# A graph-attention kernel: one gate projection moved ahead of the fifth attention visit on TensorE, and one GpSimd product moved behind the previous graph's final sum

## The chip, the cores and the metric

The kernel runs on one core of a Trainium2 chip. The metric is device time in microseconds (us), the median of several executions. The engines are named as the profile names them: PE is TensorE (PEld its weight load), DVE is VectorE, ACT is ScalarE, POOL is GpSimd, SP is SyncE, which here only issues DMAs.

## What is computed

Four residual layers work on 16 graphs of 512 nodes and 384 features, x has shape (16, 512, 384). Layers 0, 2 and 3 are graph attention (GAT) with 12 heads of 32 features; layer 1 is masked multi-head attention (MHA). The part that matters here, for each graph:

```
h    = maximum(layernorm(x), 0)
hw   = h @ W                          # 12 heads of 32
th   = tanh(hw)
attn = leaky(th @ w_src + (th @ w_dst).T)     # slope 0.2
attn = softmax(where(adj, attn, -999))
f    = elu(attn @ hw + b)
gate = sigmoid(h @ H_w.T + H_b)
x    = x + gate * f + (1 - gate) * h
```

## The kernel before

Every engine runs its own program, written out by hand, and the engines meet at semaphores. `program` holds one block for each engine. A GAT layer runs graph after graph; the unit is a **period** (`gat_periods` calls it): period i does the attention of graph i, everything that graph i+1 needs before its attention, the normalisation of graph i+2 and the finish of graph i-1. One call of `gat` covers layer 0 (16 graphs, so 16 periods), a second one layers 2 and 3 without a break (32 periods). In the last period of a call there is no next graph, so 15 + 31 = 46 periods prepare one. The MHA layer stands between the two calls and is not touched.

**The attention** of a graph is done in six visits (`VISITS`): for each of three groups of four heads, two halves of the source nodes. DVE (`weights`, L1031) makes 8 tiles of 128x512 of unnormalised attention weights per visit, `wts`, from the row factors `vb` (SBUF), a column factor `ucol` and the mask (converted to fp32 into four PSUM banks by ACT, `convert_mask`, L768). PE (`attend`, L502 and L505) multiplies them with the head values and sums the denominators. `wts` has two buffers, so `weights(v)` waits for `attend(v-2)`. The fifth visit is `attend(i, s, 4)`, called attend 4 here, and likewise weights 4.

**The tasks** of the next graph stand in the list `RING`, in the order in which PE does them between the visits: H0 to H3 (h @ W, 128 nodes each), HT0 to HT2 (transposes), D (the scores of source and target), Z0 to Z3 (h @ H_w.T, the gate projection), C (transposes of the scores), T0 to T2 (transposes of the graph after next). den, bk0, bk1 and bk2 turn the finished sums of the graph before back. Every task writes one of two PSUM banks in turn (`bank_of`: even and odd position in `RING`), and ACT empties it (`empty`, `empty_back`). A task waits until the task two places ahead of it has been emptied (`free_bank`): Z1 waits for Z0, Z2 for C, bk1 for H0. H and Z are 6 matmul records (L472), C is 4 transposes (L487), D is L482, T is L466, bk is L527.

**D and weights 4.** The task D gives the scores of graph i+1. On DVE stand, in this order: weights 2 and 3, `finish` of graph i-1 (L1043: elu of the result, then L1047: times gate), `dmax` (L1011, L1014, L1016: the maximum of D), weights 4 and 5. ACT empties D with that maximum, then Z0 and C.

**GpSimd** does in a period, in this order: `scale_o` of graph i-1 (L1245, L1248), `rsqrt` of graph i+2 (L1218, L1221), `skip_product` (L1252: hn = hn * gate, graph i), `result` (L1262: res = ex + skip, graph i-1, waits for `finish`), `skip_sum` (L1257: skip = skip - hn, graph i), `add_h` (L1227: skip = xin + hn, graph i+1), `values` (L1232: head values of graph i+1), `bias_z` (L1239, waits for the emptied Z3). ACT's `normalize` of graph i+2 (L709) waits for `skip_sum` of graph i, because it overwrites hn of graph i. SP's `load_x` (L340) of graph i+3 waits for `add_h` of graph i+1, which reads the buffer.

Of the kernel before, what the change touches and what calls it, by code (L numbers as in the profile page):

```python
# [63 lines left out]
def program(nc, x, adj, adj_t, gat_w, gat_wsd, gat_bias, wq, wk, wv, wf, mha_bias, mha_bf, out):  # L64
    ctx = ExitStack()
    with ctx:
# [365 lines left out]
        def _(pe):  # L432
# [97 lines left out]
            def gat(first, layers, off):  # L530
                def pre(i):
                    if i:
                        pe.wait_ge(m_task_free, B * MT)
                        pe.wait_ge(m_out_read, B * NT + 1)
                    for n in range(KC):
                        task(i - 2, 0, ("T", n), False, True)
                    for key in RING[:17]:
                        if key == ("H", 0):
                            pe.wait_ge(w_in, 32 * (2 if first else 1))
                        if key not in BACK:  # L540
                            task(i - 1, 1, key, False)
                    for n in range(KC):
                        task(i - 1, 1, ("T", n), False)

                def period(i, s, prev, nxt):
                    def tasks(*keys):
                        for key in keys:
                            if key in BACK:
                                if prev:
                                    turn_back(i, s, key, True, not nxt)  # L550
                            elif nxt == 2 or nxt and key[0] != "T":
                                task(i, s, key, prev)

                    attend(i, s, 0)
                    if not nxt:
                        pe.wait_ge(task_free, (i + 1) * NTASK)
                    tasks(*RING[0:5])
                    attend(i, s, 1)
                    tasks(*RING[5:11])
                    attend(i, s, 2)  # L560
                    tasks(*RING[11:12])
                    attend(i, s, 3)
                    tasks(*RING[12:14])
                    attend(i, s, 4)
                    tasks(*RING[14:16])
                    attend(i, s, 5)
                    tasks(*RING[16:20])

                def drain(i, s):
                    pe.wait_ge(back_free, i * NBACK)  # L570
                    for key in BACK:
                        turn_back(i + 1, 1 - s, key, True, True)

                def new_layer(i, layer):
                    pe.wait_ge(w_in, 96)

                gat_periods(pe, first, layers, pre, period, drain, new_layer, lambda i, layer: None)

            def mha(before):
# [116 lines left out]
        def _(act):  # L696
            act.sem_inc(m_ctx_ready, 1)

            def load_first_graph(src):
                act.dma_start(xin[:, 0], nodes(src[0])).then_inc(x_in[0], 16)  # L700
# [89 lines left out]
            def gat(first, layers, off):  # L790
                src = out if first else x
                if first:
                    act.wait_ge(stored, (first + off - B + 2) * 16 + 1)
                    act.wait_ge(m_hn_ready, B)
                load_first_graph(src)
                if first:
                    act.wait_ge(m_task_done, B * MT)
                act.dma_start(wcat[:, :, :], gat_w[1 if first else 0].rearrange("(c p) n -> p c n", p=P)).then_inc(w_in, 16)
                act.dma_start(wsd[:, :, :], gat_wsd[1 if first else 0]).then_inc(w_in, 16)
                load_second_graph(src)  # L800

                def pre(i):
                    if i:
                        act.wait_ge(m_turned, B * UNITS)
                        act.wait_ge(m_out_done, B * NT + 1)
                        act.wait_ge(m_probT_ready, B * UNITS)
                    else:
                        act.wait_ge(const_step, 4)
                    normalize(i, 0)
                    convert_mask(i, 0, 0, loads(i + off, 0))  # L810
                    convert_mask(i, 0, 1, None)
                    for n in range(KC):
                        empty(i - 2, 0, ("T", n))
                    for key in RING[:17]:
                        if key == ("D", 0):
                            normalize(i + 1, 1)
                        if key == ("C", 0):
                            act.wait_ge(dden_cleared, 2 if first else 1)
                        if key not in BACK:
                            empty(i - 1, 1, key)  # L820
                    for n in range(KC):
                        empty(i - 1, 1, ("T", n))

                def period(i, s, prev, nxt):
                    def tasks(*keys):
                        for key in keys:
                            if key in BACK:
                                if prev:
                                    empty_back(i, s, key)
                            elif nxt == 2 or nxt and key[0] != "T":  # L830
                                empty(i, s, key)

                    tasks(*RING[0:5])
                    open_gate(i, s)
                    copy_acc(i, 0)
                    tasks(*RING[5:6])
                    if prev:
                        exps(i - 1)
                    tasks(*RING[6:12])
                    copy_acc(i, 1)  # L840
                    tasks(*RING[12:14])
                    if nxt:
                        convert_mask(i + 1, 1 - s, 0, loads(i + 1 + off, 1 - s))
                    if nxt == 2:
                        normalize(i + 2, s)
                    tasks(*RING[14:16])
                    if nxt:
                        convert_mask(i + 1, 1 - s, 1, None)
                    copy_acc(i, 2)
                    copy_den(i)  # L850
                    tasks(*RING[16:20])

                def drain(i, s):
                    for key in BACK:
                        empty_back(i + 1, 1 - s, key)
                    exps(i)

                gat_periods(act, first, layers, pre, period, drain, lambda i, layer: None, lambda i, layer: None)
# [340 lines left out]
        def _(pool):  # L1199
# [50 lines left out]
            def skip_product(i, s):  # L1250
                pool.wait_ge(gate_ready, i + 1)
                nc.gpsimd.tensor_tensor(hn[:, s, :, :], hn[:, s, :, :], gate[:, s, :, :], ALU.mult).then_inc(gate_prod, 1)  # L1252
# [11 lines left out]
            def gat(first, layers, off):  # L1264
                def bias_of_h(layer):
                    pool.wait_ge(hbias_in, 16 * layer + 16)
                    met(pool)
                    nc.gpsimd.tensor_scalar(hbias[:, :], hbias[:, :], 1.0, 1.0, ALU.add, ALU.mult).then_inc(hbias_ready, 1)
                    pool.wait_ge(hbias_ready, layer + 1)

                def pre(i):
                    if i:
                        pool.wait_ge(m_masked, B * UNITS)
                        pool.wait_ge(m_pv_done, B * MPAIRS + 1)
                    nc.gpsimd.memset(dden, 0.0).then_inc(dden_cleared, 1)
                    bias_of_h(1 if first else 0)
                    pool.wait_ge(zbias_in, 16 * (2 if first else 1))
                    rsqrt(i)
                    rsqrt(i + 1)
                    add_h(i, 0)  # L1280
                    values(i, 0)
                    bias_z(i, 0)

                def period(i, s, prev, nxt):
                    if prev:
                        scale_o(i - 1)
                    if nxt == 2:
                        rsqrt(i + 2)
                    skip_product(i, s)
                    if prev:  # L1290
                        result(i - 1, 1 - s, off)
                    skip_sum(i, s)
                    if nxt:
                        add_h(i + 1, 1 - s)
                        values(i + 1, 1 - s)
                        bias_z(i + 1, 1 - s)

                def drain(i, s):
                    scale_o(i)
                    result(i, s, off)  # L1300

                gat_periods(pool, first, layers, pre, period, drain,
                            lambda i, layer: pool.wait_ge(zbias_in, 48), lambda i, layer: bias_of_h(2))

# [90 lines left out]
```

## Time and profile before

| | |
|---|---|
| median of 3 runs | 3463.11 us (3456.76 to 3464.11) |
| the profiled execution, its own time | 3462.71 us |
| its span in the trace | 3460.9 us |
| PE busy | 3231.0 us, 93% |
| DVE busy | 2747.5 us, 79% |
| ACT busy | 1779.3 us, 51% |
| POOL busy | 1684.8 us, 49% |

Busy time is the time with an instruction in execution. It includes what an instruction spends held up inside, which is why two records of one instruction with the same shapes can differ in length. Times of the rows below are us from the start of the span; one period of layer 0 (from attend 0 at 467 us, and the period before it) is used as the sample.

### The profile page before, as it was taken

How to read it: one execution, taken by the hardware profiler on the slowest of the kernel's cores; microseconds unless marked ns; L12 is line 12 of the kernel's file. 1: busy time of each engine (PE TensorE's matmuls, PEld its weight loads, DVE VectorE, ACT ScalarE, POOL GpSimd, SP SyncE). 2: the span in 40 equal slices, each digit the busy share in tenths (PEclk: the TensorE clock that was granted, in tenths of full speed). 3: DMA queues.
4: the chain of work that ended last, by engine and by line, in shares of the span. 5: the costliest groups of instructions: out<-in, count | busy, mean ns of one | idle time of the engine just before them, and what ended most of it. 6: DMA issues, size and time to landing. Idle time of an engine off the chain costs nothing.

```text
span 3460.9 us, 56766 instructions
## 1 busy us (share of the span) xinstructions
PE 3231.0 (93%) x18528; PEld 1542.6 (45%) x18528; DVE 2747.5 (79%) x5099; ACT 1779.3 (51%) x3249; POOL 1684.8 (49%) x924
## 2 busy tenths in 40 slices
PE   6999999986999999999999799999999999999996
PEld 3444444433555555555555344444443444444442
DVE  4998999984667667767676398999888999988986
ACT  3445445434666566666665254454544445454552
POOL 3556566652333333333333245666655566665555
PEclk9999999997999999999999899999999999999998
DMA  2233333212000100010010223332223333222331
GB/s 104 96 116 116 116 116 116 93 67 85 31 31 31 61 31 31 31 61 31 31 45 23 102 108 117 116 116 91 95 102 133 119 117 116 92 95 102 116 104 65
DMA packets 136247, 291.31 MB, mean 84 GB/s; under 512 B 7008, under 2 KB 115936, under 8 KB 117664
## 3 DMA queue, kind: packets, MB, share of 16 engines
q1 hardware_dynamic: 130096, 280.11, 23.3%
q10 hardware_dynamic: 6000, 9.54, 0.8%
q8 instruction: 52, 0.85, 0.1%
q14 instruction: 99, 0.81, 0.1%
HBM read 238.11 MB, written 51.51 MB: 84 GB/s over the span
## 4 chain that ended last, share of the span: by engine, by line
PE 63%; DVE 6%; issue 3%; ACT 3%; DMA 0%; POOL 0%; DVEq 0%; POOLq 0%; SPq 0%; ACTq 0%
PE bank L472 13%; PE bank L502 9%; PE bank L505 8%; PE bank L604 7%; PE bank L637 5%; PE bank L616 5%; DVE wts L1031 5%; PE bank L625 4%; PE bank L597 4%; PE bank L647 4%; PE bank L527 2%; PE bank L466 1%; PE bank L478 1%; ACT hb L723 1%; PE bank L482 1%
## 5 line engine op out<-in xcount | busy, mean ns | idle before, releaser
L1031 DVE SCALAR_TENSOR_TENSOR wts<-vb,ucol,bank 128x512 f32<-128x512 f32 x2304 | 1528.8, 738 | 128.4 <-PE bank L505 110.2
L472 PE MATMUL bank<-wcat,hnT 128*128 128x384 f32 x2304 | 805.7, 496 | 3.3 <-ACT hnT L719 1.6
L502 PE MATMUL bank<-wts,negm 128*32 128x512 f32 x4608 | 680.8, 603 | 63.7 <-DVE wts L1031 55.8
L505 PE MATMUL bank<-wts,negm 128*3 128x512 f32 x4608 | 673.0, 596 | 0.0
L472 PEld LDWEIGHTS bank<-wcat,hnT 128*128 128x128 f32 x2304 | 419.9, 190 | 412.0 <-issue 127.1
L1321 POOL TENSOR_SCALAR hn<-ex,rinv 128x512 f32<-128x512 f32 x384 | 265.3, 692 | 672.0 <-DVE rinv L1133 408.8
L1141 DVE COPY wts<-bank 128x512 f32<-128x512 f32 x384 | 260.4, 679 | 174.3 <-PE bank L625 173.9
L1239 POOL TENSOR_TENSOR gate<-zb,zbias 128x1536 f32<-128x1536 f32 x48 | 167.8, 3496 | 409.4 <-ACT zb L727 409.4
L913 ACT ACTIVATE ex<-o,nmax 128x512 f32<-128x512 f32 x384 | 275.8, 718 | 151.4 <-DVE nmax L1125 136.1
L1125 DVE CUSTOM_DVE_ANT_0 o<-bank,negm 128x512 f32<-128x512 f32 x384 | 263.7, 687 | 65.8 <-PE bank L616 46.3
L505 PEld LDWEIGHTS bank<-wts,negm 128*3 128x3 f32 x4608 | 133.1, 86 | 362.6 <-issue 362.6
L616 PE MATMUL bank<-k_parts,q_parts 128*128 128x512 f32 x768 | 276.0, 441 | 15.9 <-DVE nmax L1125 12.5
L502 PEld LDWEIGHTS bank<-wts,negm 128*32 128x32 f32 x4608 | 138.3, 110 | 339.9 <-issue 295.0
L1245 POOL TENSOR_TENSOR o<-o,rcp 128x1536 f32<-128x1536 f32 x48 | 133.4, 2780 | 318.8 <-ACT o L759 318.8
L604 PE MATMUL bank<-hnT,wcat 128*128 128x512 f32 x576 | 265.6, 598 | 1.1 <-ACT hnT L883 1.1
L1262 POOL TENSOR_TENSOR res<-ex,skip 128x1536 f32<-128x1536 f32 x48 | 167.0, 3479 | 174.4 <-DVE ex L1047 174.4
L727 ACT ACTIVATE zb<-bank 128x384 f32<-128x384 f32 x192 | 94.1, 490 | 304.0 <-PE bank L472 304.0
L625 PEld LDWEIGHTS bank<-ident,hn 128*128 128x128 f32 x1536 | 190.1, 141 | 110.3 <-issue 76.7
L625 PE MATMUL bank<-ident,hn 128*128 128x128 f32 x1536 | 231.6, 273 | 3.9 <-DVE wts L1141 1.9
L1043 DVE SCALAR_TENSOR_TENSOR ex<-ex,o 128x1536 f32<-128x1536 f32 x48 | 203.2, 4233 | 20.4 <-ACT ex L788 20.4
L723 ACT ACTIVATE hb<-bank 128x384 f32<-128x384 f32 x192 | 93.3, 486 | 215.8 <-PE bank L472 215.8
L637 PE MATMUL bank<-wts,skip 128*64 128x512 f32 x768 | 175.4, 598 | 0.8 <-DVE wts L1141 0.8
(97 smaller groups left out, 4365.4 us busy)
## 6 DMA issues: line engine op xcount, KB each, us to landing
vb<-vd SPq DMA_DIRECT2D x144, 1024.0 KB, 8.2
out<-res SPq DMA_DIRECT2D x64, 768.0 KB, 9.6
xin<-out SPq DMA_DIRECT2D x44, 768.0 KB, 8.7
maskb<-adj_t SPq DMA_DIRECT2D x48, 256.0 KB, 5.6
res<-out SPq DMA_DIRECT2D x16, 768.0 KB, 4.6
xin<-x SPq DMA_DIRECT2D x14, 768.0 KB, 8.8
maskb<-adj SPq DMA_DIRECT2D x16, 256.0 KB, 6.3
xin<-out ACTq DMA_DIRECT2D x4, 768.0 KB, 6.5
```

Source lines behind the costliest of these rows:

```text
L472: last = nc.tensor.matmul(bank[:, 0:D], hnT[:, c, n * P:(n + 1) * P], wcat[:, c, cols], start=c == 0, stop=c == KC - 1)
L502: nc.tensor.matmul(acc[32 * q:32 * q + 32, :], vals[:, s, t, Q * g + q, :], wts[:, v % 2, tt, q, :], start=t == 0, stop=t == NT - 1, tile_ ...
L505: last = nc.tensor.matmul(den[32 * q:32 * q + GROUPS, :], dden[:, s, t, Q * g + q, 2 - g:5 - g], wts[:, v % 2, tt, q, :], start=g == 0 and ...
L604: last = nc.tensor.matmul(bank[:, :], w[:, k, c * P:(c + 1) * P], hnT[:, k, :], start=k == 0, stop=k == KC - 1)
L616: last = nc.tensor.matmul(s_ps[u % 2][:, :], q_parts[:, h, t * P:(t + 1) * P], k_parts[:, part, h, :], start=part == 0, stop=part == 1)
L625: last = nc.tensor.transpose(pt_ps[u % 2][:, k * P:(k + 1) * P], probs[:, u % 3, k * P:(k + 1) * P], ident[:, :])
L637: last = nc.tensor.matmul(ctx_ps[64 * a:64 * a + 64, :], mv_tile[:, s, k, h * MD:(h + 1) * MD], probT[:, (s + q) % 2, a, k, :], start=k == ...
L913: nc.scalar.activation(expd[:, r, :], scores[:, r, :], ACT.Exp, bias=nmax[:, r:r + 1], scale=-1.0, accum_out=rsum[:, r:r + 1]).then_inc(m_ ...
L1031: last = nc.vector.scalar_tensor_tensor(out=wts[:, v % 2, tt, q, :], in0=vb[:, Q * g + q, :], scalar=ucol[:, s, t, Q * g + q:Q * g + q + 1 ...
L1125: nc.vector.tensor_tensor_reduce(out=scores[:, r, :], in0=s_ps[u % 2][:, :], in1=negm[:, s, u % NT, :], scale=-1.0, scalar=3e38, op0=ALU.a ...
L1141: nc.vector.tensor_copy(probT[:, (s + q) % 2, h % 2, :, t * P:(t + 1) * P], pt_ps[u % 2].rearrange("p (k n) -> p k n", k=NT)).then_inc(m_p ...
L1321: nc.gpsimd.tensor_scalar(probs[:, r, :], expd[:, r, :], rinv[:, r:r + 1], 1.0, ALU.mult, ALU.mult).then_inc(m_prob_ready, 1)
```

## The change

Three calls are moved; no instruction is added, removed or altered. On PE and on ACT the task Z1 joins Z0 and C: PE does it ahead of attend 4, and ACT empties it ahead of the first half of the mask conversion and of `normalize`. On GpSimd `skip_product` of graph i stands behind `result` of graph i-1 and no longer ahead of it.

```diff
@@ PE, period @@
                     attend(i, s, 3)
-                    tasks(*RING[12:14])
+                    tasks(*RING[12:15])
                     attend(i, s, 4)
-                    tasks(*RING[14:16])
+                    tasks(*RING[15:16])
                     attend(i, s, 5)
@@ ACT, period @@
                     copy_acc(i, 1)
-                    tasks(*RING[12:14])
+                    tasks(*RING[12:15])
                     if nxt:
                         convert_mask(i + 1, 1 - s, 0, loads(i + 1 + off, 1 - s))
                     if nxt == 2:
                         normalize(i + 2, s)
-                    tasks(*RING[14:16])
+                    tasks(*RING[15:16])
@@ GpSimd, period @@
-                    skip_product(i, s)
                     if prev:
                         result(i - 1, 1 - s, off)
+                    skip_product(i, s)
                     skip_sum(i, s)
```

How the instructions stand on PE between attend 3 and the end of attend 5, as a difference (the first row is Z0, the second C; each L502/L505 pair of four rows is one visit):

```order
 L472 MATMUL bank<-wcat,hnT 128x384 x3
 L487 MATMUL bank<-ident,rows 128x128 x4
-L502 MATMUL bank<-wts,negm 32x512 x4
-L505 MATMUL bank<-wts,negm 3x512 x4
-L502 MATMUL bank<-wts,negm 32x512 x4
-L505 MATMUL bank<-wts,negm 3x512 x4
-L472 MATMUL bank<-wcat,hnT 128x384 x6
+L472 MATMUL bank<-wcat,hnT 128x384 x3
+L502 MATMUL bank<-wts,negm 32x512 x4
+L505 MATMUL bank<-wts,negm 3x512 x4
+L502 MATMUL bank<-wts,negm 32x512 x4
+L505 MATMUL bank<-wts,negm 3x512 x4
+L472 MATMUL bank<-wcat,hnT 128x384 x3
```

Z1 and Z2 stood together between attend 4 and attend 5; now Z1 stands behind C and ahead of attend 4, and Z2 alone stands behind it.

ACT at the same place, from the end of C's emptying (L740) to the second half of the mask conversion:

```order
 L740 ACTIVATE dcol<-bank 128x48
 L740 ACTIVATE negm<-bank 128x48
-L768 ACTIVATE bank<-maskb 128x512 x2
-L709 ACTIVATE hn<-xin,nmr,rstd 128x384 x4
-L727 ACTIVATE zb<-bank 128x384 x2
+L727 ACTIVATE zb<-bank 128x384
+L768 ACTIVATE bank<-maskb 128x512 x2
+L709 ACTIVATE hn<-xin,nmr,rstd 128x384 x4
+L727 ACTIVATE zb<-bank 128x384
 L768 ACTIVATE bank<-maskb 128x512 x2
```

The emptying of Z1 now stands ahead of the first mask half and of the normalisation, the emptying of Z2 stays behind them.

GpSimd, from `rsqrt` to `add_h` (the ISA and REGISTER_ALU rows prepare the values that the waits compare with):

```order
 L1218 TENSOR_TENSOR rstd<-veps,mhalf 128x4
 L1221 TENSOR_TENSOR nmr<-nmean,rstd 128x4
+L1261 ISA
+L1262 TENSOR_TENSOR res<-ex,skip 128x1536
 L1251 REGISTER_ALU
 L1252 TENSOR_TENSOR hn<-hn,gate 128x1536
-L1261 ISA
-L1262 TENSOR_TENSOR res<-ex,skip 128x1536
 L1257 TENSOR_TENSOR skip<-skip,hn 128x1536
 L1227 TENSOR_TENSOR skip<-xin,hn 128x1536
```

The final sum of the graph before now comes first and the product second; all that follows keeps its place. DVE's and SP's programs are unchanged.

## Rows read from the trace of the kernel before

**Rows 1.** Windows: busy us of each engine (instructions), clock, DMA share, GB/s.

```profile
50.00:741.00 691.00, 665.26 (x4318) 283.11 (x4319) 619.63 (x967) 334.83 (x572) 397.41 (x145) 1.00 0.30 106
```

**Rows 2.** PE's waits for DVE, layer 0 (60:741): us in total, times, longest.

```profile
PE bank L502 <- DVE wts L1031: 10.6, 15, 0.7
```

**Rows 3.** The same for layers 2 and 3 (1972:3400).

```profile
PE bank L502 <- DVE wts L1031: 21.9, 31, 1.0
```

**Rows 4.** Timeline of PE, one period: start, length, line, [idle before <-releaser].

```profile
448.81 2.20 PE L472 MATMUL bank<-wcat,hnT 128*128 128x384 f32 x6
450.85 0.60 PE L487 MATMUL bank<-ident,rows 128*128 128x128 f32 x4
452.17 1.07 PE L502 MATMUL bank<-wts,negm 128*32 128x512 f32 x8 [0.72 <-DVE wts L1031]
...
455.74 4.14 PE L472 MATMUL bank<-wcat,hnT 128*128 128x384 f32 x12
459.81 1.06 PE L502 MATMUL bank<-wts,negm 128*32 128x512 f32 x8
```

**Rows 5.** Timeline of PE, another period: bk0, then bk1 with bk2, behind H0.

```profile
334.76 0.60 PE L527 MATMUL bank<-ident,accT 128*128 128x128 f32 x4
335.58 1.20 PE L527 MATMUL bank<-ident,accT 128*128 128x128 f32 x8 [0.22 <-ACT hb L723]
```

**Rows 6.** Timeline of PE's weight loads: the first one of bk1.

```profile
474.04 0.42 PEld L527 LDWEIGHTS bank<-ident,accT 128*128 128x128 f32 x4 [0.38 <-ACT hb L723]
```

**Rows 7.** Timeline of ACT: Z0 emptied, first mask half, H0 emptied.

```profile
451.05 0.49 ACT L727 ACTIVATE zb<-bank 128x384 f32<-128x384 f32 x1 [1.50 <-PE bank L472]
...
452.07 1.12 ACT L768 ACTIVATE bank<-maskb 128x512 f32<-128x512 uint8 x2
...
473.50 0.49 ACT L723 ACTIVATE hb<-bank 128x384 f32<-128x384 f32 x1 [1.68 <-PE bank L472]
```

**Rows 8.** Timeline of DVE over the same period and the next.

```profile
446.69 15.88 DVE L1031 SCALAR_TENSOR_TENSOR wts<-vb,ucol,bank 128x512 f32<-128x512 f32 x24
463.59 5.36 DVE L1031 SCALAR_TENSOR_TENSOR wts<-vb,ucol,bank 128x512 f32<-128x512 f32 x8 [1.01 <-PE bank L505]
468.86 1.93 DVE L997 BATCH_NORM_STATS2 st<-xin 128x6 f32<-128x384 f32 x4
...
484.23 4.43 DVE L1043 SCALAR_TENSOR_TENSOR ex<-ex,o 128x1536 f32<-128x1536 f32 x1
488.70 1.76 DVE L1047 SCALAR_TENSOR_TENSOR ex<-ex,gate 128x1536 f32<-128x1536 f32 x1
491.62 0.69 DVE L1011 TENSOR_REDUCE dm<-bank 96x1 f32<-96x512 f32 x1 [1.17 <-PE bank L482]
...
492.68 0.21 DVE L1016 TENSOR_SCALAR dm<-dm,nslope 96x1 f32<-96x1 f32 x1
```

**Rows 9.** Timeline of GpSimd: skip_product, result and, behind skip_sum, add_h.

```profile
483.61 3.44 POOL L1252 TENSOR_TENSOR hn<-hn,gate 128x1536 f32<-128x1536 f32 x1
490.62 3.49 POOL L1262 TENSOR_TENSOR res<-ex,skip 128x1536 f32<-128x1536 f32 x1 [3.57 <-DVE ex L1047]
...
497.50 3.48 POOL L1227 TENSOR_TENSOR skip<-xin,hn 128x1536 f32<-128x1536 f32 x1
```

**Rows 10.** Timeline of SP: load_x issued in the period before.

```profile
455.19 0.39 SPq L340 DMA_DIRECT2D xin<-x  x1
```

**Rows 11.** The page's DMA issues: KB each, median us to landing.

```profile
xin<-x SPq DMA_DIRECT2D x14, 768.0 KB, 8.8
```

**Rows 12.** Timelines around the last period of layer 0: PE, DVE, GpSimd.

```profile
768.22 1.94 PE L502 MATMUL bank<-wts,negm 128*32 128x512 f32 x8 [6.51 <-DVE wts L1031]
...
757.93 3.18 DVE L1043 SCALAR_TENSOR_TENSOR ex<-ex,o 128x1536 f32<-128x1536 f32 x1
...
790.60 1.76 DVE L1043 SCALAR_TENSOR_TENSOR ex<-ex,o 128x1536 f32<-128x1536 f32 x1 [10.19 <-ACT ex L788]
...
756.02 3.47 POOL L1252 TENSOR_TENSOR hn<-hn,gate 128x1536 f32<-128x1536 f32 x1
```

## The prediction

> **What bounds the kernel now.** I read the windows first. Over most of layer 0 PE is busy 665 of 691 us, DVE 620, ACT 335 and POOL 397, at a granted clock of 1.00 [rows 1]. PE is the bound; what it does not use is some 26 us, and the question is what it waits for. The waits of PE answer it: for DVE's weights it waits 10.6 us in 15 places in layer 0, none longer than 0.7, and 21.9 us in 31 places in layers 2 and 3 [rows 2, 3]. That is once in each of the 46 periods that prepare a graph, 32.5/46 = 0.71 us on average. The timeline of one period shows where: C starts at 450.85, and attend 4 at 452.17, after 0.72 us of waiting for weights 4; Z1 and Z2 stand behind it [rows 4]. The other side is DVE: it waited for the task D (1.17 us), took the maximum, and ran weights 4, 5 and the next 0 without a gap from 446.69 to 462.57 [rows 8]. So weights 4 cannot be earlier than D allows, and PE has 0.72 us too little to do between D and attend 4.
>
> **Z1 ahead of attend 4.** Z1 needs nothing from DVE, only the bank of Z0, which ACT empties from 451.05 to 451.54 [rows 7]. C is 4 transposes. The trace holds the same case: H0, then bk0 (4 transposes), then bk1, which waits for the bank of H0. There bk1's first matmul starts 335.58 - 334.76 = 0.82 us behind bk0's first [rows 5]; and its weight load starts at 474.04, 0.05 us behind the end of ACT's copy at 473.99 [rows 6, 7]. By that, Z1 starts between 451.54 + 0.05 = 451.59, 0.74 us behind C's start, and 0.82 us behind it, 451.67. Before, attend 4 started 1.32 us behind C's start (1.31 with the mean wait). Z1 and Z2 took 4.07 us together (455.74 to 459.81), Z0 took 2.04 alone (448.81 to 450.85) [rows 4]: splitting the pair costs nothing that the rows show. So a period is shorter by 1.31 - 0.74 = 0.57 to 1.31 - 0.82 = 0.49 us. The bound above is the whole wait, 0.71 (Z1 without any gap), the one below is 0 (C to Z1 takes as long as C to attend 4 did). I take 0.55, nearer to the weight-load row, as Z0 and C stand at exactly that distance: 46 x 0.55 = 25.3 us.
>
> **What is late next.** I lay the new order over the sample period. Z1 starts at 451.6, attend 4 at 453.65. The wait is gone if weights 4 are there: they were at 452.1, so 1.5 us remain. Attend takes 3.57 us (452.17 to 455.74), so Z2 starts at 457.2 and attend 5 at 459.26 instead of 459.81. Weights 5 are ready at 446.69 + 2 x 5.3 = 457.3: 1.9 us to spare. Weights 0 of the next graph need the buffer of attend 4. For attend 5, DVE started 463.59 - 459.81 = 3.78 us behind its start [rows 4, 8]; for attend 4 that gives 457.43, against the 457.3 at which DVE arrives. DVE loses 0.1 us there and waits a little less (it waited 1.01) ahead of weights 1. Since attend 4 is 1.5 us later and attend 5 already earlier, this is the tightest place on DVE, and it does not reach PE: weights 0 are ready at 462.8, PE wants them at 466.7.
>
> **ACT.** Z1 is emptied at 453.65 + 0.2 to 454.35 (Z0 took 0.49, and started 0.20 behind C's start [rows 4, 7]). Behind it stand the first mask half, 1.12 us, formerly from 452.07, now from 454.35 to 455.5, and then the normalisation. DVE wants the mask at 457.4: 1.9 us to spare. ACT is busy 335 of 691 us; Z2's copy finds it free.
>
> **GpSimd's product behind the result.** This part bears on DVE. L1043 took 4.43 us, and L1047, of the same shape and also with two inputs, 1.76 us [rows 8]. At the end of layer 0, where GpSimd stood still, L1043 itself took 1.76 us [rows 12]. The difference is skip_product: it ran from 483.61 to 487.05, and L1043 ended at 488.66, 1.61 us behind it [rows 8, 9]. In the last period it ended at 759.49, and L1043, 3.18 us long, at 761.11, again 1.62 behind [rows 12]. So L1043 stands still while GpSimd's two-input product runs. The Trainium skill, "SBUF — State Buffer", section "Who interferes with whom", has it as an exclusive lock on a pair of ports that GpSimd and a VectorE instruction with two SBUF inputs share; by that rule, the trace agrees, with the 1.61 and 1.62 us.
>
> With the product behind the result, which itself waits for L1047, L1043 takes 1.76 us, and the finish ends at 484.23 + 1.76 + 0.04 + 1.76 = 487.79 instead of 490.46: 2.67 us less DVE. In the middle periods this is worth nothing: DVE then waits for D 1.17 + 2.67 = 3.84 us. It does pay for the later product: the result starts at 487.95, the product at 491.39, skip_sum at 494.83, add_h at 498.27 instead of 497.50 (3.44 us apart [rows 9]). Two wait for that. The normalisation needs skip_sum's end, 498.27, which in the period before is 452.15; ACT comes for it at 455.5. The load of x goes out 0.77 us later, at 455.96 instead of 455.19, and lands 8.8 us later, at 464.8; DVE wants it at 468.3 [rows 8, 10, 11]. Both are hidden, with 3.3 and 3.5 us to spare; without DVE's relief everything would be 2.67 us later still, and both would just be hidden.
>
> **The last periods.** Where no tasks stand between the visits, DVE is the bound: PE waits 6.51 us for weights 4, and ahead of them stands L1043 with 3.18 us [rows 12]. It becomes 1.76: 1.42 us less on the path. The same happens at the end of the kernel: 2 x 1.42 = 2.8 us. Attend 5 behind it waits for weights 5, 5.3 us behind weights 4, so nothing gives that back.
>
> **The sum.** 25.3 + 2.8 = 28.1 us. 3462.7 (the profiled execution) - 28.1 = 3434.6; it stands 0.4 us below the median of the runs, which I neglect.
>
> **The rivals.**
>
> First, no gain from the port: if L1043's extra time has another cause, the last periods give nothing and the time is 3462.7 - 25.3 = 3437.4. Against it speaks the equal distance of 1.61 and 1.62 us at two lengths. 5%.
>
> Second, the wait only changes its name: Z1 starts as late behind C as attend 4 did, or as much is lost at DVE's tight place (weights 0 behind the later attend 4). Then only the ends remain: 3462.7 - 2.8 = 3459.9. For it speaks that Z1, unlike Z2, hangs on a bank emptied only 0.7 us earlier. Against it, that ACT stands idle 1.50 us ahead of Z0's copy [rows 7], and the 0.82 of rows 5. 6%.
>
> Third, slower: the moved product holds up dmax. It now runs from 491.39 to 494.83, over L1011 (491.62) and L1016 (492.68), on which weights 4 wait. If L1011 stood still until 494.83, weights 4 would be 3.21 us later, at 455.3 in the sample, and attend 4 at 455.4 instead of 453.65: 1.75 us lost against the 0.55 gained, 46 x 1.20 = 55 us, less 2.8 at the ends, 3515. It decides from 1.5 + 0.55 = 2.05 us of delay on weights 4; below that there is still a gain. Were L1016 alone held, 2.15 us, it would just cancel out: 46 x 0.15 - 2.8 = 4 us, 3466.9, no change that can be told. Against both: in the trace of before the result (490.62 to 494.11), a two-input sum of the same shape, already lay over L1011, 0.69 us long, and L1016, 0.21 us [rows 8, 9]. 4% for the first form, 1% for the second.
>
> The Trainium skill, the same section, counts `tensor_scalar`, which L1016 is, among the instructions that can take the shared ports and then fully block. By that rule the second form would come about. The row of 0.21 us shows no such hold, so it gets no more.
>
> **How the numbers follow.** The forecast has 82%; the first rival has 5, the second 6, the third 4 + 1; 2% are left for what I don't see. The forecast's own bounds are 46 x 0.71 + 2.8 = 35.5 us (3427.2) and 46 x 0.49 = 22.5 with nothing at the ends (3440.2). A median of three can lie 2 or 3 us to a side (the runs span 7 us). The range is 3426 to 3443; it leaves out the second and third rival. A measurement tells about 0.2%, 7 us, from no change; faster means below 3456.2. Faster: 82 + 5 and 2 of the second rival's 6, which may lose only a part of the gain, 0.89. Same: the other 4, the third rival's 1 and 1 unseen, 0.06. Slower: 4 and 1 unseen, 0.05.
>
> **What would show it.** In the profile of the changed kernel, PE's waits for L1031 fall from 32.5 us in 46 places to none in the middle periods, and waits of about 0.2 us appear ahead of L472 (or its weight load) for ACT's L727. The period is 45.5 to 45.6 us instead of 46.12. L1043 takes 1.76 us in all periods, DVE's wait for D is some 3.8 us, the result follows the finish at once, the normalisation never waits for GpSimd. In the last periods the wait of 6.51 us is 5.1. I would be wrong if a wait for DVE of over 0.2 us stood ahead of any visit, if Z1 started over 0.9 us behind C, or if L1011 or L1016 grew longer.

## The result, and the profile after

| | before | after |
|---|---|---|
| median | 3463.44 us (6 runs, 3456.76 to 3468.98) | 3445.77 us (6 runs, 3441.07 to 3450.15) |
| ratio | | 0.9949, 95% interval 0.9937 to 0.9962 |
| the profiled execution | 3462.71 us | 3441.07 us |
| its span | 3460.9 us | 3439.3 us |
| DVE busy | 2747.5 us | 2631.8 us |

The changed kernel is faster, by 17.7 us in the medians. I had forecast 28.1. The time lies 2.8 us above the range. The ratios here and below leave out executions that ran disturbed (5230 us once for the kernel before, 3640 and 3701 us in the repetition of the changed one).

The forecast rests on PE's path, so I read PE first. These are the three largest of its waits in layer 0 (60:735), with total us, number of times and the longest:

```profile
PE bank L478 <- ACT hb L723: 3.8, 15, 0.3
PE bank L478 <- ACT thT L729: 3.8, 15, 0.3
PE bank L527 <- ACT hb L723: 1.3, 6, 0.2
```

The row of [rows 2] is gone, and the same holds for [rows 3]: no wait for DVE's weights is left in a middle period. The timeline of PE over one period shows what stands in their place. C starts at 447.34, Z1 behind it, then attend 4, Z2, attend 5:

```profile
445.30 2.20 PE L472 MATMUL bank<-wcat,hnT 128*128 128x384 f32 x6
447.34 0.60 PE L487 MATMUL bank<-ident,rows 128*128 128x128 f32 x4
448.08 2.20 PE L472 MATMUL bank<-wcat,hnT 128*128 128x384 f32 x6
450.21 1.06 PE L502 MATMUL bank<-wts,negm 128*32 128x512 f32 x8
...
453.78 2.20 PE L472 MATMUL bank<-wcat,hnT 128*128 128x384 f32 x6
455.92 1.07 PE L502 MATMUL bank<-wts,negm 128*32 128x512 f32 x8
...
467.46 2.10 PE L472 MATMUL bank<-wcat,hnT 128*128 128x384 f32 x6
469.40 2.02 PE L527 MATMUL bank<-ident,accT 128*128 128x128 f32 x12
...
474.92 6.07 PE L472 MATMUL bank<-wcat,hnT 128*128 128x384 f32 x18
480.83 0.49 PE L478 MATMUL bank<-ident,hb 128*128 128x128 f32 x3
...
491.03 2.20 PE L472 MATMUL bank<-wcat,hnT 128*128 128x384 f32 x6
```

Two weight loads of the same stretch, those of Z1 and of H0:

```profile
448.08 1.59 PEld L472 LDWEIGHTS bank<-wcat,hnT 128*128 128x128 f32 x6 [0.38 <-ACT zb L727]
...
467.36 1.59 PEld L472 LDWEIGHTS bank<-wcat,hnT 128*128 128x128 f32 x6
```

Read the starts, not the lengths. Z1 starts 0.74 us behind C, held by the bank of Z0 (ACT's `zb` in the first of the two rows), as the weight-load row [rows 6] had promised. But from Z1's start to attend 4 it is 450.21 - 448.08 = 2.13 us, and from Z2's to attend 5 455.92 - 453.78 = 2.14. The pair had taken 4.07 [rows 4]; split, it takes 4.27. The period, Z0 to Z0, is 491.03 - 445.30 = 45.73 us against 46.12.

DVE and GpSimd in the same stretch:

```profile
480.33 1.75 DVE L1043 SCALAR_TENSOR_TENSOR ex<-ex,o 128x1536 f32<-128x1536 f32 x1
482.12 1.76 DVE L1047 SCALAR_TENSOR_TENSOR ex<-ex,gate 128x1536 f32<-128x1536 f32 x1
487.72 0.69 DVE L1011 TENSOR_REDUCE dm<-bank 96x1 f32<-96x512 f32 x1 [3.85 <-PE bank L482]
...
488.78 0.21 DVE L1016 TENSOR_SCALAR dm<-dm,nslope 96x1 f32<-96x1 f32 x1
```

```profile
484.04 3.48 POOL L1262 TENSOR_TENSOR res<-ex,skip 128x1536 f32<-128x1536 f32 x1 [4.28 <-DVE ex L1047]
487.47 3.48 POOL L1252 TENSOR_TENSOR hn<-hn,gate 128x1536 f32<-128x1536 f32 x1
```

L1043 is down from 4.43 to 1.75 us, and the freed 2.7 us went into the wait for D: 3.85 us instead of 1.17, as worked out. The product now lies over L1011 and L1016, which take 0.69 and 0.21 us as before. Over the whole trace all 48 L1043 take 1748 to 1757 ns:

```profile
L1043 DVE SCALAR_TENSOR_TENSOR ex<-ex,o x48: 1748/1750/1757, 113.8 to 3428.2; 128x1536 f32<-128x1536 f32 x48
```

In the last period of layer 0 PE waits for weights 4 1.43 us less than the 6.51 of [rows 12]:

```profile
760.70 1.94 PE L502 MATMUL bank<-wts,negm 128*32 128x512 f32 x8 [5.08 <-DVE wts L1031]
```

**Where the 21.6 us between the two spans come from.** I take the starts of three stages: the first matmul of layer 0 (17.39 us before, 17.42 after), of the MHA layer and of layer 2. First the kernel before, then the changed one:

```profile
804.46 2.89 PE L594 MATMUL bank<-ident,hn 128*128 128x128 f32 x12 [22.48 <-ACT hn L874]
...
1932.83 1.94 PE L466 MATMUL bank<-ident,hn 128*128 128x128 f32 x8 [12.60 <-ACT hn L709]
```

```profile
796.95 2.89 PE L594 MATMUL bank<-ident,hn 128*128 128x128 f32 x12 [22.48 <-ACT hn L874]
...
1919.77 1.94 PE L466 MATMUL bank<-ident,hn 128*128 128x128 f32 x8 [12.72 <-ACT hn L709]
```

Layer 0 gained 787.07 - 779.53 = 7.5 us. The MHA layer, in which no instruction was moved, "gained" 1128.4 - 1122.8 = 5.6: that is scatter between executions, since the same stage took 1127.8, 1129.3 and 1131.0 us in the traces of three of the runs below (1129.3 is the changed kernel again). Layers 2 and 3 gained 8.6 us, though they have twice the periods. Two places there took longer, both behind a gap of PE: the stretch from the first transposes of layer 2 to the first C, and the switch to layer 3. For the first of them, the windows before and after:

```profile
1932.83:1954.63 21.80, 17.86 (x61) 10.05 (x61) 1.06 (x4) 10.98 (x21) 4.58 (x3) 0.82 0.12 36
```

```profile
1919.77:1943.95 24.18, 20.25 (x60) 11.03 (x61) 1.06 (x4) 10.97 (x21) 4.58 (x3) 0.73 0.11 33
```

PE had stood still 12.6 us ahead of both. Its clock stayed at the lower level longer in the changed kernel's trace: the granted mean is 0.73 instead of 0.82, and the stretch is 2.4 us longer. Neither part of the change goes with it: among the runs below, the one with the TensorE part alone took 21.7 us for this stretch, the one with the GpSimd part alone 24.4, and one that has both parts 21.7.

The switch to layer 3 is another matter. PE waits there 4.2 to 4.4 us for new weights, and from C to C the period took 52.77 us instead of 51.95. This did repeat: 52.74 and 52.75 us with the TensorE part alone and with the changed kernel again, 51.89 with the GpSimd part alone. The visit behind the wait, attend 0, is where it is lost, in windows of the kernel before and of the changed one:

```profile
2663.82:2669.09 5.27, 5.27 (x33) 1.14 (x33) 0.01 (x1) 0.00 (x0) 0.00 (x0) 0.68 0.85 257
```

```profile
2647.82:2654.03 6.21, 6.21 (x33) 1.20 (x33) 0.00 (x0) 0.00 (x0) 0.00 (x0) 0.57 0.73 223
```

It takes 5.3 us at a granted clock of 0.68 or 0.67 in the two traces with PE's old order, and 6.2 to 6.4 us at 0.55 to 0.57 in the three with the changed kernel's. The other orders tried below do not share it: with the pair ahead, for one, the visit takes 5.27 us again, in two traces. So the loss goes with PE's order and not with the execution, as far as so few traces can tell; why, no run shows.

The 29 other intervals of layers 2 and 3 are 0.36 us shorter in the mean, and so are those of layer 0. So the change itself is worth 46 x 0.36 - 1.2 (the switch: 0.36 not gained, 0.82 lost) + 2 x 1.43 = 18.2 us (19.4 without the switch), and the rest of the 21.6 is scatter.

### The profile page after: what moved, and what is told of

Same layout as the page of the kernel before. It is cut to its first block, busy times and chain, and to the rows that moved or that the text cites. A ratio compares the mean times of both kernels' runs of the same rounds, so it can differ in the third digit from the quotient of the medians.

```text
span 3439.3 us, 56766 instructions
## 1 busy us (share of the span) xinstructions
PE 3237.9 (94%) x18528; PEld 1535.6 (45%) x18528; DVE 2631.8 (77%) x5099; ACT 1773.6 (52%) x3249; POOL 1686.9 (49%) x924
## 4 chain that ended last, share of the span: by engine, by line
PE 69%; ACT 3%; issue 2%; DVE 1%; DMA 0%; POOL 0%; POOLq 0%; DVEq 0%; SPq 0%; ACTq 0%
PE bank L472 16%; PE bank L502 10%; PE bank L505 10%; PE bank L604 7%; PE bank L637 5%; PE bank L616 5%; PE bank L625 4%; PE bank L647 4%; PE bank L597 4%; PE bank L527 2%; PE bank L466 1%; PE bank L478 1%; ACT hb L723 1%; ACT zb L727 1%; PE bank L482 1%
## 5 line engine op out<-in xcount | busy, mean ns | idle before, releaser
L472 PE MATMUL bank<-wcat,hnT 128*128 128x384 f32 x2304 | 820.0, 500 | 10.0 <-ACT hnT L719 1.6
L502 PE MATMUL bank<-wts,negm 128*32 128x512 f32 x4608 | 681.9, 604 | 28.5 <-DVE wts L1031 20.1
L505 PE MATMUL bank<-wts,negm 128*3 128x512 f32 x4608 | 672.8, 596 | 0.0
L505 PEld LDWEIGHTS bank<-wts,negm 128*3 128x3 f32 x4608 | 132.5, 86 | 364.5 <-issue 364.5
L502 PEld LDWEIGHTS bank<-wts,negm 128*32 128x32 f32 x4608 | 137.7, 110 | 319.5 <-issue 286.4
L727 ACT ACTIVATE zb<-bank 128x384 f32<-128x384 f32 x192 | 94.2, 491 | 299.0 <-PE bank L472 299.0
L1011 DVE TENSOR_REDUCE dm<-bank 96x1 f32<-96x512 f32 x48 | 33.0, 688 | 221.1 <-PE bank L482 221.1
```

What stands on the lines that cost most here:

```text
L472: last = nc.tensor.matmul(bank[:, 0:D], hnT[:, c, n * P:(n + 1) * P], wcat[:, c, cols], start=c == 0, stop=c == KC - 1)
L502: nc.tensor.matmul(acc[32 * q:32 * q + 32, :], vals[:, s, t, Q * g + q, :], wts[:, v % 2, tt, q, :], start=t == 0, stop=t == NT - 1, tile_ ...
L505: last = nc.tensor.matmul(den[32 * q:32 * q + GROUPS, :], dden[:, s, t, Q * g + q, 2 - g:5 - g], wts[:, v % 2, tt, q, :], start=g == 0 and ...
```

## The experiments

The theory with which I went into them: the two parts do one thing each (Z1 shortens the middle periods, the product the two ends), and the missing gain is the price of splitting the pair of projections. The rivals: the two parts need each other, or the loss is particular to Z1's place behind C.

### The TensorE part alone

```diff
 # GpSimd, period
+                    skip_product(i, s)
                     if prev:
                         result(i - 1, 1 - s, off)
-                    skip_product(i, s)
                     skip_sum(i, s)
```

(Here and below the diffs are against the changed kernel, if nothing else is said.)

> Z1 ahead of attend 4 on PE and ACT, GpSimd's product where it was. Theory (each of the two parts does one thing: this one shortens the 46 periods, the product only the two last periods): a middle period of 45.73 us as in the changed kernel, no wait for DVE's weights in it, L1043 at 4.43 us, and the wait of 6.5 us for weights 4 in the last periods unchanged; time about 2.9 us above the changed kernel's 3445.8, so 3448.6, ratio to before 0.996. Rival (the later product frees DVE, and that is needed for the periods to shrink): weights 4 late again, a wait for DVE of some tenths of a us ahead of attend 4, a period nearer to 46.1, ratio 0.998 or above.

Measured 3446.47 us, ratio 0.9959 (0.9945 to 0.9972). The period is 45.73 us, no wait for DVE in it; L1043 4436 ns in the median; the wait at the end of layer 0 is 6.52 us. The theory holds. The difference to the changed kernel that it expects, 2.9 us, is within the scatter of the medians; the traces show it at the ends.

### The GpSimd part alone

```diff
 # against the kernel before: GpSimd, period
-                    skip_product(i, s)
                     if prev:
                         result(i - 1, 1 - s, off)
+                    skip_product(i, s)
                     skip_sum(i, s)
```

> The product behind the result, PE and ACT as before. Theory (DVE's relief lies under its wait for D): L1043 at 1.76 us in all periods, DVE's wait for D grows from 1.17 to 3.85 us, the period stays 46.12 us and PE waits 0.72 us ahead of attend 4 as before; only the last periods gain, 2 x 1.42 us, 3460.6 us, ratio 0.999. Rival (the relief moves weights 4 forward): the wait of 0.72 us shrinks and the ratio is below 0.996.

Measured 3460.65 us, ratio 0.9995 (0.9986 to 1.0004). PE's wait for the weights in layer 0:

```profile
PE bank L502 <- DVE wts L1031: 10.5, 15, 0.7
```

That is the row of [rows 2], 10.6, unchanged, with L1043 at 1751 ns in the median: 2.7 us less DVE per period and nothing of it reaches PE. The wait at the end of layer 0 is 5.08 us. The theory holds.

### The pair kept together, ahead of attend 4

```diff
 # PE, period
-                    tasks(*RING[12:15])
+                    tasks(*RING[12:16])
                     attend(i, s, 4)
-                    tasks(*RING[15:16])
                     attend(i, s, 5)
 # ACT, period
-                    tasks(*RING[12:15])
+                    tasks(*RING[12:16])
                     if nxt:
                         convert_mask(i + 1, 1 - s, 0, loads(i + 1 + off, 1 - s))
                     if nxt == 2:
                         normalize(i + 2, s)
-                    tasks(*RING[15:16])
```

> Z1 and Z2 both ahead of attend 4, attend 4 and 5 together behind them, product behind the result. Theory (what ate part of the gain is that the pair was split: a run of projections ahead of a visit cost 2.13 us for one and 4.07 for two, so each further run costs about 0.2 us, and one more change between visits and projections falls away here): the pair takes 4.07 again against 2 x 2.13, the visits together some 0.1 us less, a period of about 45.4 us instead of 45.73, no wait for DVE; 46 x 0.33 = 15 us less than the changed kernel, 3431 us, ratio 0.9905. DVE gets weights 0 of the next graph started 2 us later, and that stays within its slack. Rival (the loss comes with Z1 following C's transposes and the bank of Z0, not with the split): the period stays at 45.7, ratio 0.995; second rival (DVE's weights 0 too late for the next attend 0): a wait for DVE ahead of attend 0 or 1, ratio above 0.995.

Measured 3428.43 us, ratio 0.9907 (0.9894 to 0.9921). PE's timeline:

```profile
447.57 0.60 PE L487 MATMUL bank<-ident,rows 128*128 128x128 f32 x4
448.32 4.14 PE L472 MATMUL bank<-wcat,hnT 128*128 128x384 f32 x12
452.39 1.06 PE L502 MATMUL bank<-wts,negm 128*32 128x512 f32 x8
...
459.39 2.20 PE L472 MATMUL bank<-wcat,hnT 128*128 128x384 f32 x6
```

The pair takes 452.39 - 448.32 = 4.07 us again, behind C as well as behind a visit, and the two visits together 7.00 instead of 2 x 3.57. The period is 45.40. The two sizes together, 0.20 and 0.14, are the 0.33 by which the period is shorter than the changed kernel's. So the loss was the split, not Z1's place behind C, whose 0.75 us are there too.

### A split where nothing was waited for

```diff
 # PE, period
-                    tasks(*RING[0:5])
+                    tasks(*RING[0:6])
                     attend(i, s, 1)
-                    tasks(*RING[5:11])
+                    tasks(*RING[6:11])
```

> The changed kernel with H1 moved ahead of attend 1, where nothing waits: the run H1, H2, H3 is split into H1 (behind bk2, ahead of attend 1) and H2, H3. Theory (splitting a run costs by itself): no new wait in the trace, H1 in its new place about 2.1 us up to attend 1, H2 and H3 4.0, so each middle period about 0.1 to 0.2 us longer than 45.73; 46 x 0.1 to 0.2 = 5 to 9 us, 3450 to 3455 us, ratio 0.9965 to 0.998. Rival (splitting is free, the loss was particular to Z1's place): period 45.73, ratio 0.995.

Measured 3460.95 us, ratio 0.9999 (0.9990 to 1.0008): no gain over the kernel before is left. PE's timeline, and the weight load of H1:

```profile
473.79 2.02 PE L527 MATMUL bank<-ident,accT 128*128 128x128 f32 x12
475.88 2.20 PE L472 MATMUL bank<-wcat,hnT 128*128 128x384 f32 x6
478.01 1.07 PE L502 MATMUL bank<-wts,negm 128*32 128x512 f32 x8
...
481.58 4.14 PE L472 MATMUL bank<-wcat,hnT 128*128 128x384 f32 x12
485.56 0.49 PE L478 MATMUL bank<-ident,hb 128*128 128x128 f32 x3
```

```profile
475.88 1.59 PEld L472 LDWEIGHTS bank<-wcat,hnT 128*128 128x128 f32 x6 [0.31 <-ACT o L759]
```

H1 alone takes 2.13 us, H2 and H3 3.98, together 6.11, where the run of three took 480.83 - 474.92 = 5.91: 0.20 for the split, the theory's upper end. But the period grew by 0.35, from 45.73 to 46.08. The other 0.14 are the time from bk0 to H1, 2.09 us instead of the 1.95 to attend 1: H1 waits for the bank of bk1, which ACT has just emptied (the weight-load row). I had not counted that, and the expectation missed the time by 6 to 11 us.

### The changed kernel again

> The changed kernel itself, timed again beside the next three on the same chip. Theory (the trace's own sum: 46 periods shorter by 0.39 us, the two ends by 1.43 each, 20.8 us; executions scatter by some 4 us): ratio 0.994 to 0.996. Rival (its first six runs were drawn low or high by the scatter, and the predicted 28 us are there after all): ratio 0.992.

There is no edit. Ratio 0.9940 (0.9925 to 0.9954), beside the first six runs' 0.9949: 20.8 and 17.7 us, around the 18.2 of the traces. The forecast's 28.1 us, 0.992, lies outside both intervals.

### Z2 joined with Z3 instead

```diff
 # PE, period
                     tasks(*RING[12:15])
                     attend(i, s, 4)
-                    tasks(*RING[15:16])
                     attend(i, s, 5)
+                    tasks(*RING[15:16])
                     tasks(*RING[16:20])
 # ACT, period: the copy of Z2 moved likewise, behind copy_den
```

> From the changed kernel: Z2 moved behind attend 5 (PE and ACT), so that attend 4 and 5 stand together and Z2 and Z3 are one run. Theory (what counts is the number of runs and of changes between visits and projections): as many as with the pair ahead, whose period was 45.40 us; but attend 5 now stands 3.43 us behind attend 4, and weights 5 are ready 5.3 us behind weights 4, so a wait for DVE of 0.2 to 0.3 us ahead of attend 5: period 45.6 to 45.7, ratio 0.993 to 0.995. Rival (the gain of the pair ahead came from Z2's place ahead of attend 4, as more work between D and attend 4, not from joining): attend 5 without a wait and a period of 45.73 or more, ratio 0.995 or above.

Measured 3438.34 us, ratio 0.9924 (0.9911 to 0.9937); period 45.59.

```profile
448.95 1.07 PE L502 MATMUL bank<-wts,negm 128*32 128x512 f32 x8
...
452.58 1.07 PE L502 MATMUL bank<-wts,negm 128*32 128x512 f32 x8
...
456.15 4.14 PE L472 MATMUL bank<-wcat,hnT 128*128 128x384 f32 x12
460.12 1.94 PE L466 MATMUL bank<-ident,hn 128*128 128x128 f32 x12
```

```profile
452.58 0.16 PEld L502 LDWEIGHTS bank<-wts,negm 128*32 128x32 f32 x8 [0.92 <-DVE wts L1030]
```

Attend 5 starts 3.63 us behind attend 4, where with the pair ahead both took 7.00 in all, so 3.43 for the first: 0.20 us of waiting for weights 5. PE's matmul rows show no wait here; the weight load of attend 5 names DVE. Z2 and Z3 take 3.97. The mechanism came out as expected, and the period at the edge of what I expected; the ratio is 0.0006 below it. It is 0.19 us per period behind the pair ahead, and 0.14 ahead of the changed kernel: joining pays here too, and Z2's place isn't what mattered.

### Attend 0 and 1 joined as well

```diff
 # against the pair ahead: PE, period
                     attend(i, s, 0)
+                    attend(i, s, 1)
                     if not nxt:
                         pe.wait_ge(task_free, (i + 1) * NTASK)
-                    tasks(*RING[0:5])
-                    attend(i, s, 1)
-                    tasks(*RING[5:11])
+                    tasks(*RING[0:11])
```

> The pair ahead, and in addition attend 0 and 1 together, den, H0, bk0 to bk2 behind them joined with H1 to H3. Theory (fewer changes pay, as long as DVE keeps up): one change less, 0.14 us for the joined visits and up to 0.1 for the run, less 0.14 for the bank of bk1 ahead of H1; weights 1 are ready at about the time at which attend 1 wants them (DVE 466.7, PE 466.8 in the trace of the pair ahead): period 45.2 to 45.4, ratio 0.988 to 0.991. Rival (DVE is now the one behind: GpSimd gets the turned sums 3.4 us later, the finish ends 3.3 us later, close to D): a wait for DVE of some tenths ahead of attend 1 or 4, period over 45.5, ratio above 0.992.

Measured 3580.83 us, ratio 1.0341 (1.0328 to 1.0355), and neither account foresaw it. PE's largest wait in layer 0:

```profile
PE bank L478 <- ACT hb L721: 30.5, 14, 2.3
```

PE waits for ACT, not for DVE, 2.3 us ahead of HT0. ACT's timeline shows why:

```profile
456.79 1.57 ACT L786 ACTIVATE ex<-o,minus 128x1536 f32<-128x1536 f32 x1 [2.58 <-POOL o L1245]
458.27 0.85 ACT L721 ACTIVATE hb<-bank 128x384 f32<-128x384 f32 x2
```

The copies of H2 and H3 stand behind the exponential, which waits for GpSimd. With attend 1 between bk2 and H1, that wait was covered; without it, PE arrives some 3.4 us earlier.

### The same with ACT's list in PE's order

```diff
 # against the kernel with joined visits: ACT, period
-                    tasks(*RING[0:5])
-                    open_gate(i, s)
+                    tasks(*RING[0:6])
                     copy_acc(i, 0)
-                    tasks(*RING[5:6])
+                    tasks(*RING[6:11])
                     if prev:
                         exps(i - 1)
-                    tasks(*RING[6:12])
+                    open_gate(i, s)
+                    tasks(*RING[11:12])
```

> The kernel with joined visits (e7, period 48.14 us) with ACT's list put in the order in which PE now makes the tasks: H1, H2, H3 and the three transposes are emptied ahead of the exponential and the gate's two activations, which stood ahead of or between them. Theory (e7's loss is ACT: the copies of H2 and H3 stand behind the exponential of L786, which waits for GpSimd): the waits of 2.3 and 0.3 us ahead of HT0 and H3 go, period 45.3 to 45.6, ratio 0.990 to 0.993. Rival (e7's loss is DVE, which gets the turned denominators later and starts weights 2 late): the period stays above 47 us, ratio above 1.01.

Measured 3443.94 us, ratio 0.9942 (0.9923 to 0.9960). The period is 45.44 instead of 48.14, so it was ACT's order, and DVE was not the cause. The ratio is above what I expected. The middle periods are no shorter than with the pair ahead (45.40), and the last periods lose. From bk0 to H1 it is 476.20 - 474.11 = 2.09 us, as in the run with H1 moved, so H1 again waits for the bank. PE's timeline at the end of layer 0:

```profile
741.44 1.06 PE L502 MATMUL bank<-wts,negm 128*32 128x512 f32 x8 [1.63 <-DVE wts L1028]
...
751.67 1.94 PE L502 MATMUL bank<-wts,negm 128*32 128x512 f32 x8 [3.66 <-DVE wts L1028]
...
765.67 1.93 PE L502 MATMUL bank<-wts,negm 128*32 128x512 f32 x8 [4.00 <-DVE wts L1028]
```

These are 9.3 us; the pair ahead has three waits at this place too, 0.81 us (for ACT), 1.48 and 5.08, 7.4 in all. From the last C of layer 0 to the first matmul of the MHA layer it is 80.1 us against the pair ahead's 75.4, so the end of this layer costs 4.7 us. That DVE gets the turned sums late there is my reading, which no run tests, and the rest of the 15.5 us between the two medians I did not take apart.

### The pair ahead with the product in its old place

```diff
 # against the pair ahead: GpSimd, period
+                    skip_product(i, s)
                     if prev:
                         result(i - 1, 1 - s, off)
-                    skip_product(i, s)
```

> The pair ahead with GpSimd's product in its old place. Theory (DVE's relief is hidden by its wait for D, 3.85 us in the pair ahead, 1.17 without the relief): period 45.40 unchanged, L1043 4.43 us, only the ends 2.9 us longer: 3431.3 us, ratio 0.9915. Rival (with the pair ahead DVE runs without a gap from weights 0 to the finish, so the relief is needed): a wait ahead of attend 4 again, period over 45.6, ratio above 0.994.

Measured 3433.34 us, ratio 0.9910 (0.9897 to 0.9923). DVE's timeline:

```profile
480.12 4.44 DVE L1041 SCALAR_TENSOR_TENSOR ex<-ex,o 128x1536 f32<-128x1536 f32 x1
487.52 0.69 DVE L1009 TENSOR_REDUCE dm<-bank 96x1 f32<-96x512 f32 x1 [1.16 <-PE bank L482]
```

1.16 us of waiting for D are left, and the period is 45.40: even with DVE busy without a gap from weights 0 to the finish, its relief is not needed in the middle. The theory holds there. At the end of layer 0 the wait for weights 4 is 6.05 us against the pair ahead's 5.08, 0.97 apart and not 1.43.

### A version that beats both: C behind the run Z0, Z1, Z2

```diff
 # against the pair ahead
 RING = (... ("D", 0),
-        ("Z", 0), ("C", 0), ("Z", 1), ("Z", 2), ("Z", 3), ...
+        ("Z", 0), ("Z", 1), ("Z", 2), ("C", 0), ("Z", 3), ...
```

> The pair ahead, and C moved behind Z2: PE makes Z0, Z1, Z2 as one run and then C, all ahead of attend 4. Theory (each further run of projections costs 0.1 us for its start and the same again for its end ahead of a visit, and Z1 waits 0.25 us for Z0's bank where C lies between them): Z0 to the start of attend 4 takes 5.92 + 0.5 to 0.6 = 6.5 us instead of 6.85, period 45.05 us instead of 45.40, 16 us less than with the pair ahead: 3412 us, ratio 0.986. Rival (the 0.25 us is not a wait for the bank but the price of matmuls behind transposes, or C now waits for Z1's bank as long as Z1 waited for Z0's): period 45.3 to 45.4, ratio 0.990. Rival (the later C holds up GpSimd's head values or the weights of the next graph): a wait for DVE or GpSimd ahead of attend 0, ratio above 0.992.

Measured 3408.97 us, ratio 0.9843 (0.9825 to 0.9861). PE's timeline, and the row of GpSimd that waits for the later C:

```profile
441.48 6.07 PE L472 MATMUL bank<-wcat,hnT 128*128 128x384 f32 x18
447.39 0.60 PE L487 MATMUL bank<-ident,rows 128*128 128x128 f32 x4
447.92 1.07 PE L502 MATMUL bank<-wts,negm 128*32 128x512 f32 x8
```

```profile
448.65 2.78 POOL L1230 TENSOR_TENSOR negm<-hb,dcol 128x1536 f32<-128x1536 f32 x1 [0.21 <-ACT negm L739]
```

The three projections take 5.91 us, C 0.53 up to attend 4, in all 6.44 (6.5 expected); the period is 44.98 (45.05 expected). GpSimd waits 0.21 us for C's copy, and no wait of PE for GpSimd follows from it. The theory's sizes hold, and both rivals fall. The kernel takes 1.6% less than the one before, three times what the change under study gave.

## Why the prediction was wrong

**The step that failed** is the size of one term in the part on Z1: "splitting the pair costs nothing that the rows show". I set Z1 and Z2 at 2.04 us each, the 2.04 being Z0's [rows 4], and 2 x 2.04 = 4.08 agreed with the pair's 4.07. Z0 was the wrong row to take: it stands behind a visit but ahead of transposes, while Z1 and Z2 would both end at a visit. Z1 and Z2 took 2.13 and 2.14. A single projection takes 1.94 us between transposes (H0: 469.40 - 467.46), 2.04 with a visit on one side, 2.13 with a visit, or a wait, ahead and a visit behind; the run of three took 3 x 1.94 + 0.09, the pair 2 x 1.94 + 0.19. So each run pays 0.1 us at its start behind a visit or a wait, and 0.1 us at its end ahead of a visit; a split pays both once more, 0.20 us. For the start the weight loads agree: H0's begins at 467.36, 0.10 us ahead of its first matmul and still behind transposes without a gap, Z1's together with its first matmul at 448.08. What makes up the 0.1 us at the end stays open. That the pair's average of 2.035 equalled Z0's 2.04 was a coincidence of two different sums. The trace of the kernel before held these prices already (H0 alone 473.30 - 471.36 = 1.94 us, the run of three 484.72 - 478.81 = 5.91), but I had not compared runs with different neighbours. The run with H1 moved measured the same 0.20 at another place, the pair ahead took it away, and C behind the run took away one more start and the bank's wait.

With it the term reads: 1.31 - 0.74 - 0.20 = 0.37 us per period; the traces show 0.36. 46 x 0.36 = 16.6 us where I had 25.3, and the switch of layers seems to take 1.2 of it back, for which the forecast had no term.

**The rest**, point by point:

- Z1's start: 0.74 us behind C, as the weight load of bk1 had it. The wait for ACT's L727 stands in the row of the weight load, as one of the two places that I had named.
- The wait for weights 4 is gone, and no other wait for DVE came in the middle periods. The price lay on PE itself, where I had looked for none; of my rivals, none had it, and "nothing left to wait for" was taken for "nothing left to pay".
- The relief of L1043: 1.75 us in all 48, the wait for D 3.85 (3.84 worked out), the result 0.2 us behind the finish. Its worth in the middle is nothing, by two runs; at the ends it is 1.43 us each (1.42 worked out). L1043 lost its 2.7 us when nothing about it changed but what GpSimd ran beside it. The Trainium skill, "SBUF — State Buffer", section "Who interferes with whom", calls the ports that the two share an exclusive lock; by that rule, the trace agrees.
- The third rival, the product over L1011 and L1016: 0.69 and 0.21 us, no hold. By the same section of the Trainium skill `tensor_scalar` can contend for the shared ports, where its operands meet certain conditions; this one, 96x1, was not seen to wait for them.
- The range was too narrow: its upper end came from the bank's wait, 0.49 per period, and had no bound for what the split itself costs. I had named a bound of 0 for the period's gain, for another reason (Z1 as late behind C as attend 4 had been), and then left it out of the range.
- The scatter: the prediction allowed 2 or 3 us for a median; the MHA stage alone differs by up to 8 us between traces. Without it the miss would be no smaller: the traces' own 18.2 us are 9.9 below the forecast.

## What to carry to other kernels

When work is moved into a gap, price it by a row that has the same neighbours on both sides, not by the same instruction elsewhere: here one projection costs 1.94, 2.04 or 2.13 us. Moving a whole run is worth more than moving a part of it, and before moving it look for what splits the runs already: the split pair gave 0.36 us per period, the pair kept whole another 0.33, and C behind the run a further 0.42. And each engine that follows the moved work, ACT here, must get the same order, or it becomes the wait (3.4% in one run).

## What the runs showed of the hardware

- A change between fp32 projections (128x384) and the visits' matmuls (32 and 3 columns) costs PE about 0.1 us at either end of the run of projections (1.94, 2.04 and 2.13 us for the same projection), and two visits together are 0.14 us shorter than two apart (7.00 against 2 x 3.57). Between projections and transposes no such price appears (H0, with transposes on both sides, takes 1.94 us).
- A short wait can stand in one view of PE and not in the other: attend 5 in the run with Z2 joined to Z3 started 3.63 us behind attend 4 instead of 3.43, its matmul row shows no wait, and its weight load shows one for DVE.
- After a gap of 12.6 us, the same work took 21.6 to 21.8 us at a granted mean clock of 0.82 or 0.83 in some traces and 24.2 to 24.4 us at 0.72 or 0.73 in others, and neither part of the change decided which.
- After a gap of 4.2 to 4.4 us, at the switch of layers, it went with PE's order: the visit behind it took 5.3 us at a granted 0.67 or 0.68 in two traces of the old order and two of the pair ahead, and 6.2 to 6.4 us at 0.55 to 0.57 in all three of the changed kernel's.
- A two-input VectorE instruction of 128x1536 took 4.43 us beside GpSimd's two-input product of 3.44 us and 1.75 us without it; `tensor_reduce` and `tensor_scalar` of 96 rows ran 0.69 and 0.21 us beside the same product.
